# Subtracting the row maxima in cross attention: a product per score block, or an addition on VectorE

### What does this kernel compute?

```python
# x: (8, 100, 1024), context: (8, 722, 1024); 16 query heads, 4 key heads, head size 128
q = rope(rms_norm((x @ wq).reshape(B, L, 16, 128), q_norm_w))
k = concat([rms_norm(context @ wk_ctx), rope(rms_norm(x @ wk, k_norm_w))])
v = concat([context @ wv_ctx, x @ wv])
scores = einsum('blhd,bmhd->bhlm', q, k) / sqrt(128) + causal_mask   # repeated key heads
out = einsum('bhlm,bmhd->blhd', softmax(scores), v)
x = layernorm(x + out.reshape(B, L, 2048) @ wo)
```

### What does the change do?

The diagonal is multiplied by ones once per group (`spread`) and not once per block; ScalarE copies the result, the negated maxima over all partitions, to SBUF (`less`). VectorE adds it to each score block while it moves the block from PSUM to the ring of exponentials (`lowered`), and ScalarE takes the exponential in place. ScalarE makes the diagonal, one head per instruction, and scales the heads 2 to 4 by their roots (`head_normed`). The query blocks, some of VectorE's steps and the first score block change their place in the order. The new semaphores are left out below.

```diff
@@ -169,7 +169,7 @@
         c.AHEAD = far("AHEAD", [T, MASKED], F32R)
         c.ONER = far("ONER", [T, P], F32R)
         c.NM = far("NM", [T, 2, GRP])
-        c.SHIFT = far("SHIFT", [T, 2, GRP, T], F32R)
+        c.SHIFT, c.LESS = far("SHIFT", [T, GRP, T], F32R), far("LESS", [P, GT])
         c.E = far("E", [P, RING, GT])
         c.TOTAL = far("TOTAL", [P, GT])
         c.INV, c.OF = far("INV", [P, GT]), far("OF", [P, 2, GT])
@@ -435,7 +436,7 @@
 
 
 
-QUERY_AT = (1, 4, 6, 6, 6, 6, 6, 6, 6, 7, 7)
+QUERY_AT = (1, 5, 7, 8, 8, 8, 8, 8, 8, 8, 8)
 OUTPUT_AT = ((0, 0, 1, 2, 3, 4, 5, 6), (0, 0, 1, 2, 3, 4, 5, 6), (0, 0, 0, 0, 1, 2, 2, 2))
 
 HI_AT = ((C_AWO + 4, 1, 2), (C_AWO + 5, 1, 5), (C_AWO + 6, 2, 3), (C_AWO + 7, 2, 5))
@@ -787,6 +788,34 @@
         own_variance(c, act, f"head{e}", c.SS[0:T, 0:QUAD], 1.0 / HD, 1e-6, T, QUAD)
         root(c, act, f"head{e}", T, QUAD)
 
+    def head_normed(e):
+
+        act.wait_ge(c.newton, sum(newton_steps(x) for x in ROOTS
+                                  if ROOTS[x] <= ROOTS[f"head{e}"]))
+        act.wait_ge(c.h_parts, 3 * e)
+        for h in range(QUAD):
+            cols = slice(h * HD, (h + 1) * HD)
+            ins = act.activation(c.QN[:, cols], c.PS[0:T, HEAD_BANKS[e], cols], ACT.Copy,
+                                 scale=c.ROOT[0:T, root_cols(f"head{e}", QUAD)][:, h:h + 1])
+        ins.then_inc(c.h_scaled, 1)
+
+    def shift(g):
+
+        act.wait_ge(c.maxed, GRP * g + GRP)
+        if g:
+            act.wait_ge(c.spread, g)
+        for h in range(GRP):
+            ins = act.activation(c.SHIFT[:, h, :], c.ID[0:T, 0:T], ACT.Copy,
+                                 scale=c.NM[:, g % 2, h:h + 1])
+        ins.then_inc(c.shift_made, 1)
+
+    def less(g):
+
+        act.wait_ge(c.spread, g + 1)
+        if g:
+            act.wait_ge(c.lowered, KB * g)
+        act.activation(c.LESS[:], c.PS[:, 7, 0:GT], ACT.Copy).then_inc(c.less_made, 1)
+
     def head_hi(e):
         act.wait_ge(c.h_turned, e + 1)
         src = c.PS[:, HEAD_TURN[e], 0:GT]
@@ -826,20 +855,16 @@
             head_squares(2)
         if step == C_SELF + 9:
             head_root(2)
+            head_normed(2)
         if step == C_SELF + 10:
             head_squares(3)
+            shift(0)
+            less(0)
 
     def exponential(n):
-        g, b = n // KB, n % KB
-        rows = KEY_ROWS[b]
-        act.wait_ge(c.s_raw, n + 1)
-        if n >= RING:
-
-            before = n - RING
-            act.wait_ge(c.weighed, before + 1)
-            act.wait_ge(c.totalled, (KB - 1) * (before // KB) + max(before % KB, 1))
-        act.activation(c.E[0:rows, n % RING, :], c.PS[0:rows, 2 + n % 2, 0:GT], ACT.Exp,
-                       scale=SCALE).then_inc(c.e_made, 1)
+        part = c.E[0:KEY_ROWS[n % KB], n % RING, :]
+        act.wait_ge(c.lowered, n + 1)
+        act.activation(part, part, ACT.Exp, scale=SCALE).then_inc(c.e_made, 1)
 
     def output_hi(g):
         if g in PLAIN_GROUPS:
@@ -872,6 +897,12 @@
                 head_squares(4)
             if b == 1 and g < 2:
                 head_root(3 + g)
+            if b == 3 and g < 2:
+                head_normed(3 + g)
+            if b == 5 and g + 1 < KV_N:
+                shift(g + 1)
+            if b == 6 and g + 1 < KV_N:
+                less(g + 1)
             for chunk, group, at in HI_AT:
                 if (g, b) == (group, at):
                     split_hi(c, act, chunk)
@@ -1041,6 +1072,8 @@
 
     def head_scaled(e):
         refine(c, dve, f"head{e}", T, QUAD)
+        if e >= 2:
+            return
         inv = c.ROOT[0:T, root_cols(f"head{e}", QUAD)]
         dve.tensor_tensor(heads4(c.QN[:]), heads4(c.PS[0:T, HEAD_BANKS[e], :]),
                           inv.unsqueeze(2).broadcast_to([T, QUAD, HD]),
@@ -1088,14 +1121,20 @@
         dve.tensor_reduce(c.NM[:, g % 2, h:h + 1], c.PS[0:T, 6:8, 0:CUT], AX.XY, ALU.max,
                           negate=True).then_inc(c.maxed, 1)
 
-    def shift(g):
-        dve.wait_ge(c.maxed, GRP * g + GRP)
-        if g >= 2:
-            dve.wait_ge(c.s_raw, KB * (g - 1))
-        dve.tensor_tensor(c.SHIFT[:, g % 2, :, :], c.ID[0:T, 0:T].unsqueeze(1)
-                          .broadcast_to([T, GRP, T]),
-                          c.NM[:, g % 2, :].unsqueeze(2).broadcast_to([T, GRP, T]),
-                          ALU.mult).then_inc(c.shift_made, 1)
+    def lowered(n):
+
+        g, b = n // KB, n % KB
+        rows = KEY_ROWS[b]
+        dve.wait_ge(c.s_raw, n + 1)
+        if b == 0:
+            dve.wait_ge(c.less_made, g + 1)
+        if n >= RING:
+
+            before = n - RING
+            dve.wait_ge(c.weighed, before + 1)
+            dve.wait_ge(c.totalled, (KB - 1) * (before // KB) + max(before % KB, 1))
+        dve.tensor_tensor(c.E[0:rows, n % RING, :], c.PS[0:rows, 2 + n % 2, 0:GT],
+                          c.LESS[0:rows, :], ALU.add).then_inc(c.lowered, 1)
 
     def output(g):
 
@@ -1141,26 +1180,31 @@
             head_scaled(2)
         if step == C_SELF + 10:
             maximum(0, 3)
-            shift(0)
             head_cos(2)
             head_sin(2)
+    lowered(0)
+    lowered(1)
     for g in range(KV_N):
         for b in range(KB):
+            if g + 1 < KV_N and 1 <= b <= GRP:
+                maximum(g + 1, b - 1)
+            if b + 2 < KB:
+                lowered(KB * g + b + 2)
             if b == 0 and g < 3:
                 head_lo(2 + g)
             if b == 1 and g:
                 output_lo(g - 1)
-            if g + 1 < KV_N and 1 <= b <= GRP:
-                maximum(g + 1, b - 1)
-            if g < 2 and b == 3:
+            if g < 2 and b == 2:
                 head_scaled(3 + g)
+            if g < 2 and b == 4:
+                head_cos(3 + g)
+            if g < 2 and b == 5:
+                head_sin(3 + g)
             if b in VECTOR_AT[g]:
                 vector_lo(c, dve, C_AWO + 2 * g + VECTOR_AT[g].index(b))
         if g + 1 < KV_N:
-            shift(g + 1)
-        if g < 2:
-            head_cos(3 + g)
-            head_sin(3 + g)
+            lowered(KB * (g + 1))
+            lowered(KB * (g + 1) + 1)
         output(g)
     output_lo(KV_N - 1)
     vector_lo(c, dve, C_FFN)
@@ -1383,6 +1427,8 @@
         if h == 0:
 
             pe.wait_ge(c.h_hi if g < 2 else c.h_lo, g + 2)
+            if g:
+                pe.wait_ge(c.less_made, g)
             if g == 0:
                 pe.wait_ge(c.mask_made, 7)
 
@@ -1404,24 +1450,27 @@
         out = c.PS[0:rows, 2 + n % 2, 0:GT]
         if b == 0:
 
-            pe.wait_ge(c.shift_made, g + 1)
             pe.wait_ge(c.h_lo, g + 2)
         if n < 2:
 
             pe.wait_ge(c.h_scaled, 2 + n)
         else:
 
-            pe.wait_ge(c.e_made, n - 1)
-        pe.matmul(out, c.ONER[:, 0:rows], c.SHIFT[:, g % 2, :, :].rearrange("p h t -> p (h t)"),
-                  start=True, stop=False)
+            pe.wait_ge(c.lowered, n - 1)
         if b == CB:
             pe.matmul(out, c.AHEAD[:, MASKED - T:], c.SAME[:].rearrange("p h t -> p (h t)"),
-                      start=False, stop=False)
+                      start=True, stop=False)
         kh, kl = c.KTH[:, g, at], c.KTL[:, g, at]
         qh, ql = c.QTH[:, g % 2, :], c.QTL[:, g % 2, :]
-        pe.matmul(out, kh, qh, start=False, stop=False)
+        pe.matmul(out, kh, qh, start=b < CB, stop=False)
         pe.matmul(out, kl, qh, start=False, stop=False)
         pe.matmul(out, kh, ql, start=False, stop=True).then_inc(c.s_raw, 1)
+
+    def spread(g):
+
+        pe.wait_ge(c.shift_made, g + 1)
+        pe.matmul(c.PS[:, 7, 0:GT], c.ONER[:], c.SHIFT[:].rearrange("p h t -> p (h t)"),
+                  start=True, stop=True).then_inc(c.spread, 1)
 
     def weigh(n):
 
@@ -1526,6 +1575,8 @@
             else:
                 output_blocks(g - 1, OUTPUT_AT[g - 1][b], OUTPUT_AT[g - 1][b + 1])
             weigh(n)
+            if b == KB - 2 and g + 1 < KV_N:
+                spread(g + 1)
         total(g)
         if g + 1 < KV_N:
             keyed(KB * (g + 1))
@@ -1539,8 +1590,9 @@
     maxima(0, 2)
     query_blocks(QUERY_AT[0], QUERY_AT[1])
     maxima(0, 3)
+    keyed(0)
     query_blocks(QUERY_AT[1], QUERY_AT[2])
-    keyed(0)
+    spread(0)
     keyed(1)
     query_blocks(QUERY_AT[2], QUERY_AT[3])
     for g in range(KV_N):
```

More of the change, by code:

```diff
@@ L217, in semaphores @@
     c.m_raw, c.maxed, c.shift_made = sem("m_raw"), sem("maxed"), sem("shift_made")
+    c.spread, c.less_made, c.lowered = sem("spread"), sem("less_made"), sem("lowered")
     c.s_raw, c.e_made = sem("s_raw"), sem("e_made")
```

### Where does the old version spend its time?

How to read it: one execution, slowest core, us unless ns; L and a number is a source line. 1 busy time by engine, 2 the same in 40 slices (tenths; PEclk the granted TensorE clock), 3 DMA queues, 4 the chain that set the end, 5 groups by cost and what they waited for, 6 DMA issues and landing times.

```text
span 443.8 us, 5134 instructions; the slowest of 8 cores (442.8 to 443.8 us)
## 1 busy us (share of the span) xinstructions
PE 433.8 (98%) x2004; PEld 316.7 (71%) x2004; DVE 333.1 (75%) x326; ACT 270.7 (61%) x316; POOL 33.6 (8%) x33
## 2 busy tenths in 40 slices
PE   9999999999999999999899999999999999999993
PEld 8777887777777776677676666687777777777772
DVE  2633573999699598899775666579997987987964
ACT  4631434878878974696235444269767767777751
POOL 0000000000000001000134254500000000000000
PEclk9999999999999999999999999999999999999998
DMA  7999705999999999999616345597999999999201
GB/s 231 291 318 325 245 1 185 312 323 344 342 343 340 343 335 338 327 337 340 219 40 245 134 151 196 183 310 265 310 336 326 335 352 346 343 343 332 95 1 37
DMA packets 19512, 116.74 MB, mean 263 GB/s; under 512 B 3428, under 2 KB 4012, under 8 KB 6048
## 3 DMA queue, kind: packets, MB, share of 16 engines
q1 hardware_dynamic: 19378, 116.21, 78.5%
q10 hardware_dynamic: 110, 0.20, 0.1%
HBM read 116.00 MB, written 0.41 MB: 262 GB/s over the span
## 4 chain that ended last, share of the span: by engine, by line
PE 91%; DVE 5%; POOL 1%; ACT 1%; issue 0%; POOLq 0%; DVEq 0%
PE PS L367 17%; PE PS L368 17%; PE PS L371 17%; PE PS L338 5%; PE PS L339 4%; PE PS L340 4%; PE PS L1207 4%; PE PS L1439 3%; PE PS L1468 3%; PE PS L622 2%; PE PS L597 2%; DVE LO L319 2%; POOL TOTAL L521 1%; PE PS L1415 1%; PE PS L1422 1%; PE PS L1424 1%
## 5 line engine op out<-in xcount | busy, mean ns | idle before, releaser
L319 DVE TENSOR_TENSOR LO<-RAW,HI 128x2048 fp32r<-128x2048 f32 x83 | 187.2, 2284 | 17.0 <-ACT HI L312 17.0
L312 ACT ACTIVATE HI<-RAW 128x2048 fp32r<-128x2048 f32 x83 | 158.3, 1915 | 52.2 <-PE PS L371 36.7
L367 PE MATMUL PS<-HI,XH 128*100 128x512 f32 x240 | 95.7, 399 | 0.0
L368 PE MATMUL PS<-HI,XL 128*100 128x512 f32 x240 | 94.5, 394 | 0.0
L371 PE MATMUL PS<-LO,XH 128*100 128x512 f32 x204 | 55.2, 392 | 0.0
L367 PEld LDWEIGHTS PS<-HI,XH 128*100 128x100 f32 x240 | 39.5, 164 | 15.6
L368 PEld LDWEIGHTS PS<-HI,XL 128*100 128x100 f32 x240 | 39.4, 164 | 15.3
L371 PEld LDWEIGHTS PS<-LO,XH 128*100 128x100 f32 x204 | 33.5, 164 | 13.9
L319 DVE TENSOR_TENSOR MORE_LO<-MORE_RAW,HI 128x2048 fp32r<-128x2048 f32 x16 | 37.4, 2340 | 2.0 <-ACT HI L312 2.0
L312 ACT ACTIVATE HI<-MORE_RAW 128x2048 fp32r<-128x2048 f32 x16 | 30.8, 1927 | 9.2 <-PE PS L371 8.1
L841 ACT ACTIVATE E<-PS 128x400 f32<-128x400 f32 (+2 forms) x28 | 14.1, 503 | 30.2 <-PE PS L1424 30.2
(11 more groups left out here) (183 smaller groups left out, 644.4 us busy)
## 6 DMA issues: line engine op xcount, KB each, us to landing
RAW<-weights_dram SPq DMA_DIRECT2D x89, 1024.0 KB, 10.3
MORE_RAW<-weights_dram SPq DMA_DIRECT2D x16, 1024.0 KB, 10.1
CR<-context_dram SPq DMA_DIRECT2D x7, 361.0 KB, 11.4
RAW<-weights_dram SPq DMA_DIRECT2D x4, 256.0 KB, 6.8
XT<-x_t_dram SPq DMA_DIRECT2D x1, 400.0 KB, 15.4
R<-x_dram SPq DMA_DIRECT2D x1, 400.0 KB
CX<-context_dram SPq DMA_DIRECT2D x1, 328.0 KB, 15.3
DECAY<-decay_dram SPq DMA_DIRECT2D x1, 312.5 KB
```

The source lines that it names most:

```text
L312: act.activation(c.HI[:, hi_slot(chunk), :], raw, ACT.Copy).then_inc(c.w_hi, 1)
L319: dve.tensor_tensor(low, raw, c.HI[:, hi_slot(chunk), :].bitcast(F32), ALU.subtract).then_inc(c.w_lo, 1)
L367: pe.matmul(out, xh(k), wh, start=first and k == 0, stop=False, skip_group_check=True)
L368: pe.matmul(out, xl(k), wh, start=False, stop=False, skip_group_check=True)
```

### How fast was the old version?

| what | value |
| --- | --- |
| time of the kernel, median | 445.86 us |
| the profiled execution's own time | 445.65 us |
| its span on the slowest core | 443.8 us |
| TensorE busy | 433.8 us (98%) |
| VectorE busy | 333.1 us (75%) |
| ScalarE busy | 270.7 us (61%) |
| GpSimd busy | 33.6 us (8%) |

### What was expected?

The prediction took TensorE to bound the kernel where the change acts, busy 67.55 of 68.00 us. It summed 445.9 - 4.3 (products removed) + 2 (given back) = 443.6 us, range 440.8 to 447.0 us.

### What happened to the run time?

The edit cost 0.79% of the run time.

The kernel after takes 449.62 us (median), the kernel before 445.85 us. Each median is over four executions, of which one, above 503 us, had a die at a lower clock; the ratio leaves these out: 1.0079, 95% interval 1.0065 to 1.0092, which is 3.5 us slower. The forecast was 443.6 us, with a range that ended at 447.0 us.

A forecast was written before the change was run, and what follows sets the result against it.

The forecast's parts named there:

- a gain of 4.3 us for 24 products less: On TensorE, 28 shift products go and 4 spreading products come; 24 x 0.18 us = 4.3 us, all on the path.
- 2 us of new waits: Sum given back: 1.3 us in group 2, group 0 without filler, and a chain two steps longer at the start.
- ScalarE, which has room: Diagonals (839 ns each) and two or three head products move to ScalarE, busy 27.86 us from 216 to 284 us.
- VectorE's order: VectorE would hold about 55 us of a stretch of 64, taking work in order, so some blocks would wait.
- waits in group 2 and at the end of group 0: Group 2: 1.3 us of TensorE waiting around a 2281 ns remainder; group 0: filler lost, VectorE about 14 us, TensorE about 12.
- The addition: VectorE gets 28 additions from PSUM, priced at 570 ns by the nearest row, so 16.0 us come in.
- the rival that put the time at 450 us: VectorE's order paces every block: 0.3 us of waiting for each of 28 blocks, 8.4 us, giving 450 us.
- The idle time ahead of the stage: TensorE idles 0.81 us in the 10 us before the stage; filling it pays back part of group 0's loss.
- The feed-forward stage: The stage after the change keeps TensorE busy, so what is gained should survive; no size given.

### Why was the prediction wrong?

The forecast was 443.6 us, from a gain of 4.3 us for 24 products less, and 2 us of new waits; the kernel took 449.62 us. Of the 6 us between, 1.75 us are a gain that was taken too large, and the rest are waits three times as costly as allowed for: the changed kernel lies 6.2 us above the kernel before without the 24 products (443.45 us).

**Main cause.** The slowdown is that ScalarE, and no longer VectorE, makes the diagonal of the maxima, and that TensorE has to wait for it, with nothing left to do, ahead of the spread, the one product per group of ones and the diagonal. With the diagonal alone put back on VectorE, the changed kernel took 446.43 us, a ratio of 1.0008 (0.9999 to 1.0018) to the kernel before where the change had 1.0079, so 3.2 of the 3.5 us went. On ScalarE the diagonal is four instructions, 1.2 us for a group against a mean of 0.84 us for the one instruction on VectorE, and it stands behind the squares of a head at the start and behind the exponential of the last key block in the later groups. TensorE stood 1.07 us ahead of the first spread and 1.15 us ahead of the second, where the kernel before had 0.58 us and none. Put into the kernel before by itself, the same move cost 0.7 us; the rest needs the new place of the spread, ahead of a group's last weighing, or the emptier order around it, and which of the two is open.

**"ScalarE, which has room": the step that failed.** The forecast moved the diagonal to ScalarE at no cost of its own, because ScalarE had room: it was busy for 27.86 of 68 us. But an instruction on a chain is priced by what stands ahead of it in its engine's order and by its own length, and the diagonal got worse in both: 3.2 us. That the chain at the start is longer was seen, and was put into a lump of 2 us with everything else.

**The clock, which the forecast left out.** Nearly half of these 3.2 us are not the waits themselves. Behind waits of 1.15 us for the diagonal and 1.61 us for the output at the end of the first group of heads, group 0, the granted clock of TensorE went from 2.4 to 1.2 GHz on a part of the cores (mean 0.57 from 238 to 242 us on the slowest), and their group 1 took 16.33 us against 14.69 us on an undisturbed core. One such core among eight sets the time. With ten products that compute nothing put into these two idle stretches, every core kept the full clock and the kernel took 448.16 us, 1.5 us less. With the diagonal back on VectorE the 1.61 us stayed and no core lost the clock, so the 1.61 us alone did not make it fall. The Trainium skill, "TensorE: Matmul & The Clock Gate", section "A second HAM failure mode: psum-queue depth-cycling", tells of a kernel in which frequent short idling between groups of matmuls made the gate swing between its two rates. This trace agrees in that the clock fell to a mean of 0.57 behind waits of under 2 us; it shows one fall here and not a swing.

**The gain: 24 products at 0.18 us each, all on the path; the mis-sized term.** The forecast took the 4.3 us whole. With the 24 products left out of the kernel before and nothing put in their place, it took 443.45 us: 2.55 us less. The 0.18 us per product is right in group 1, where the spacing of the blocks fell from 2.76 to 2.57 us. In group 0 it fell only from 1.88 and 1.90 us to 1.86 and 1.85 us. There TensorE's own work filled the blocks of the kernel before, but a loop only 0.03 to 0.04 us shorter ran beside it: product for the maxima, VectorE's maximum of 1.01 us, next product for the maxima. With a product gone this loop sets the pace, though the records of TensorE's products still show it busy all the time; the wait stands in the rows of the weight loads (0.53 us for the maximum in each block). At the end of the last group TensorE waits for GpSimd's sum, 0.22 us before and 0.7 us with the products gone, so part of the gain there only became a wait.

**VectorE's order.** The forecast expected waits in group 2 and at the end of group 0, and both came, in part at other places. The addition took 570 ns, as said, and does not pace every block: in group 1 the blocks come 0.19 us closer, as they do with the products simply left out. So the rival that put the time at 450 us, by VectorE's order holding up every block, was near the number by another mechanism. What the rest of the change costs, the addition with its order, is seen with the diagonal back on VectorE: 446.43 us, 3.0 us above the kernel without the products. There group 2 takes 15.38 us against 14.43 us without the products, TensorE waits 1.61 and 0.6 us at two ends of groups for the output, which stands on VectorE behind two additions, and 1.3 us for GpSimd's last sum. How much of these 3.0 us another order could win back stays open: one that moved the output ahead and a remainder (the low part of a weight tile) back took 448.99 us; there the moved remainder met GpSimd's sums, one of which took 5.60 us.

**What held.** The idle time ahead of the stage was filled, though the way from there to the first weighing became 0.96 us longer all the same (10.14 against 9.18 us). The feed-forward stage passed the difference on: from the sum over keys of group 3 to the end it took 159.4 us before and after (443.8 - 284.4 on core 0 before, 447.3 - 287.95 on core 0 after).

### What carries over to other kernels?

Before counting a removed product as time won, look at the spacing of the blocks and at what the weight loads wait for: right under a full TensorE there may lie a loop through another engine that is nearly as long, and it takes over as soon as a product goes. Price a step that moves to an engine with room by its place in that engine's order and by its own length, and ask where TensorE meets its result in its own order. Count idle stretches of a microsecond or two twice: once as waiting, and once for the clock that may follow on one core of eight.

### What did the runs show of the hardware that was not expected?

- In the changed kernel waits of 1.15 and 1.61 us, with some 4 us of work between them, came ahead of a fall of the granted clock to the lower level on 1 to 4 of 8 cores. In the profiled execution all eight cores had these two waits within 0.02 us, and the clock fell on two; what sets these two apart no run shows. It stayed up on all cores with 0.46 and 0.91 us (query blocks back between the two), and with 0.37 and 1.61 us (diagonal back on VectorE); behind a single wait of 2.74 us it fell on all eight. The loss was 1.5 us by the time of the kernel with its idle stretches filled, and 1.64 us by the length of group 1 on a core with the fall and one without.
- GpSimd's sum of two 128x400 blocks took about 1.05 us while VectorE worked from PSUM or stood still, and 2.9 us beside VectorE's remainder of two 128x2048 tiles in SBUF (the difference of the two), as these lines of the kernel after show:

```profile
280.65 1.05 POOL L522 TENSOR_TENSOR TOTAL<-TOTAL,E 128x400 f32<-128x400 f32 x1 [0.69 <-ACT E L867]
281.88 2.89 POOL L522 TENSOR_TENSOR TOTAL<-TOTAL,E 128x400 f32<-128x400 f32 x1 [0.18 <-ACT E L867]
284.98 2.92 POOL L522 TENSOR_TENSOR TOTAL<-TOTAL,E 82x400 f32<-82x400 f32 x1 [0.22 <-ACT E L867]
```

```profile
280.65 0.57 DVE L1136 TENSOR_TENSOR E<-PS,LESS 128x400 f32<-128x400 f32 x1 [0.17 <-PE PS L1467]
281.14 2.70 DVE L320 TENSOR_TENSOR LO<-RAW,HI 128x2048 fp32r<-128x2048 f32 x1
...
284.74 2.27 DVE L320 TENSOR_TENSOR MORE_LO<-MORE_RAW,HI 128x2048 fp32r<-128x2048 f32 x1
```

The first sum runs beside an addition from PSUM. The second and third begin beside a remainder and end 0.93 and 0.89 us behind its end, so they took little less than a whole sum from there on. The remainder that began while the first sum ran took 2.70 us; the one that began ahead of its sum took 2.27 us. The Trainium skill, "SBUF — State Buffer", section "SBUF: two separate sides", calls the port pair that the two engines share an exclusive lock, held for a whole instruction, which VectorE takes when both its inputs lie in SBUF. These lines agree with it: their ends lie as if each engine had waited out the other's instruction.
